# First attention of a two-layer model on eight cores: four PSUM banks for maxima, three for single score tiles, another order of units, and products in pairs

## The chip, the cores and the metric

The kernel runs on all 8 cores of one Trainium2 chip (two dies of four cores). Each core has TensorE (PE), VectorE (DVE), ScalarE (ACT), GpSimd (POOL) and SyncE (SP), which here issues the transfers. The metric is the device time of the slowest core in microseconds (us). Times before are 1341.82, 1346.76 and 1351.0 us, the median 1346.76 us. The profiled execution took 1346.11 us.

## What is computed

Two layers, each an attention and a feed-forward part, with layer norms around each. The change touches the first attention: 2048 tokens, width 256, 16 heads of 16, causal.

```
att = einsum('bhqd,bhkd->bhqk', q, k) / sqrt(HEAD_DIM)
att = where(causal, -1e9, att); att = softmax(att, axis=-1)
out = einsum('bhqk,bhkd->bhqd', att, v)
```

## The kernel before

Each core computes the whole first attention (`narrow_attention`) for all 16 heads, as 8 pairs of heads (`PAIRS`). A **unit** `(p, qi)` is a pair of heads and one of four groups of 512 queries; k numbers the 32 units. The softmax is done in two passes, and the work is a list of steps that `NarrowSteps` writes out once; every engine walks the same list and does what is its own, in that order:

- `X`: scores of 128 queries against up to 512 keys for one head (PE, L1166), only for their row maximum, which DVE reduces (L1277). On the diagonal two small matmuls with an identity add the mask (L1173). 640 of them.
- `R`: the negated maxima of a unit (L1284) are transposed by PE (L1180), split in a high and a low part by ACT (L1239) and DVE (L1290), and written by four small transfers (L1097) as extra rows of the queries, so that the later scores come out with the maximum taken off. 32 of them.
- `H` and `S`: the scores proper of head 1 and head 0, 128 keys by up to 512 queries (PE, L1191). After `S`, ACT takes the exponential of both heads at once, 128x1024 (L1247); POOL clears the triangle on diagonal blocks (L1143). 320 pairs.
- `PV`: a **double step** (two `H`/`S` pairs, jj) times the values, in the four column groups of the array (PE, L1214). 160 of them, each two double steps (`LAG`) after its scores.
- `W`: when a unit's products are done, ACT copies them out (L1254), PE collapses the four groups (L1223), DVE takes the reciprocal of the row sums (L1300) and multiplies (L1302) into V. 32 of them.

`X`, `R` and `W` share a ring of three PSUM banks, `M` (`RING = 3`); scores have two double banks, `S`; products have one bank, `O`. Keys and queries of head 0 lie on partitions 0 to 49, of head 1 on 64 to 113 (`ops.side`), so two matmuls of different heads can run at a time in the two halves of the array, while `PV`, `W` and `R` need all rows. In the steady state a double step reads `X0 H X1 S X0 H X1 S PV`, the digit being the head. Transfers for the pair after next (`ops.load`, two pairs are held) and the rows of the maxima go through SP's queue in the order of the list. The maxima run ahead of the scores: `near`, `done + 6` and `4 * s + 52` set how far, and `LEAD = 5` makes those of a unit ready five double steps before its first score.

The first attention lies between 90 and 603 us of the profiled span. Before it, the projections write q and k to memory (`split_qk`), and SP may issue no row of maxima until those writes have landed (`ops.stored`, L778). After it comes the output projection (L948 and on), behind a barrier.

## Time and profile before

| | us |
|---|---|
| runs: median, lowest, highest | 1346.76, 1341.82, 1351.0 |
| profiled execution, its span on core 5 (slowest) | 1346.11, 1344.4 |
| first attention on core 5 | 90 to 603 |
| busy in the span: PE, DVE, ACT, POOL | 1114.6, 820.2, 650.8, 246.4 |

In the rows below, "busy" is the union of an engine's instructions, so overlapping instructions count once: four maxima of 512 columns, each recorded as 0.68 us, stand as one row of 2.48 us when they follow one another. In a timeline the first column is the start, the second the time from the first start to the last end of the merged instructions, and the brackets tell how long the engine had sat idle and what released it. PEclk is the granted clock of TensorE, 1.00 for 2.4 GHz and 0.50 for 1.2 GHz.

### The profile page before, as it was taken

The page shows a single profiled execution, that of the slowest core. Times are in us where ns is not written, and L with a number is a line of the kernel's source. Part 1 is how long each engine was busy: PE and PEld are TensorE (multiplying, and loading weights), DVE is VectorE, ACT ScalarE, POOL GpSimd, SP SyncE. Part 2 cuts the span into 40 slices and gives each one's busy share as a digit, 9 for nine tenths or more (in the row PEclk, how much of TensorE's full clock was granted, in tenths as well). Part 3 has the DMA queues.
Part 4 walks back from the last instruction along what each step waited for, and adds up shares of the span by engine and source line. Part 5 has one row for each costly group of instructions (what it writes and reads, how often), then busy time and mean ns, then how long its engine had stood idle before and what let it go on. Part 6 is the DMA issues. An engine that isn't in the chain of part 4 may idle for free. (4 is left out here: it accounts for less than half of the span.)

```text
span 1344.4 us, 21240 instructions; the slowest of 8 cores (1329.8 to 1344.4 us)
## 1 busy us (share of the span) xinstructions
PE 1114.6 (83%) x7584; PEld 797.8 (59%) x7584; DVE 820.2 (61%) x1825; ACT 650.8 (48%) x1062; POOL 246.4 (18%) x279
## 2 busy tenths in 40 slices
PE   2926989999999999984699993589999999984886
PEld 2823434344444444434588873478888888874775
DVE  4335687778788787816555557455555555543786
ACT  3401465566666666674522236234435444344444
POOL 2010010101011110102100003242221321201664
PEclk9955698799999999997699996789999999996999
DMA  3891003033030312003110100210111101004840
GB/s 94 201 121 24 1 2 49 9 41 45 6 48 2 49 22 29 2 1 86 24 25 16 25 0 1 55 32 1 32 32 33 32 1 32 17 1 145 228 148 9
DMA packets 38419, 57.93 MB, mean 43 GB/s; under 512 B 9963, under 2 KB 30253, under 8 KB 35885
## 3 DMA queue, kind: packets, MB, share of 16 engines
q1 hardware_dynamic: 38317, 56.57, 19.9%
q8 instruction: 64, 1.05, 0.3%
q14 instruction: 38, 0.31, 0.1%
HBM read 47.57 MB, written 8.72 MB: 42 GB/s over the span
## 5 line engine op out<-in xcount | busy, mean ns | idle before, releaser
L1277 DVE TENSOR_REDUCE n_pieces<-n_M 128x1 f32<-128x512 f32 (+3 forms) x640 | 348.0, 602 | 66.1 <-PE n_M L1166 59.0
L1166 PE MATMUL n_M<-keys,queries 48*128 48x512 f32 (+2 forms) x640 | 246.3, 465 | 59.3 <-DVE n_pieces L1277 26.8
L1191 PE MATMUL n_S<-queries,keys 50*128 50x512 f32 (+2 forms) x640 | 235.2, 452 | 13.7 <-DMA queries<-n_rows 11.5
L1166 PEld LDWEIGHTS n_M<-keys,queries 48*128 48x128 f32 x640 | 117.4, 200 | 202.8 <-DVE n_pieces L1277 142.8
L1247 ACT ACTIVATE N<-n_S 128x1024 f32<-128x1024 f32 (+3 forms) x160 | 141.2, 898 | 76.3 <-PE n_S L1191 74.3
L1247 ACT ACTIVATE X<-n_S 128x1024 f32<-128x1024 f32 (+3 forms) x160 | 140.4, 900 | 77.9 <-PE n_S L1191 76.0
L1191 PEld LDWEIGHTS n_S<-queries,keys 50*128 50x128 f32 x640 | 108.2, 193 | 26.5 <-DMA queries<-n_rows 12.3
L1561 PE MATMUL w_O<-w_rowsH,w_ptH 128*128 128x256 f32 x320 | 96.2, 301 | 3.6 <-DVE w_ptL L1744 2.8
L1637 ACT CAST w_ptH<-w_TR 128x512 fp32r<-128x512 f32 x80 | 46.8, 585 | 103.9 <-PE w_TR L1544 103.9
L1561 PE MATMUL w_O<-w_rowsH,w_ptL 128*128 128x256 f32 x320 | 90.2, 282 | 0.0
L1491 PE MATMUL w_S<-xH,w_reach 128*128 128x512 f32 x256 | 89.0, 399 | 1.4 <-DVE w_reach L1696 1.4
L1561 PE MATMUL w_O<-w_rowsL,w_ptH 128*128 128x256 f32 x320 | 90.1, 282 | 0.0
L1214 PE MATMUL n_O<-X,Y 128*32 128x512 f32 (+3 forms) x640 | 83.0, 569 | 0.0
L1214 PE MATMUL n_O<-N,Y 128*32 128x512 f32 (+3 forms) x640 | 81.2, 561 | 0.0
L1143 POOL TENSOR_SCALAR_AFFINE_SELECT N<-N 128x256 f32<-128x256 f32 x64 | 25.9, 406 | 294.7 <-ACT N L1247 294.7
L1864 POOL TENSOR_TENSOR e_wL<-e_wS,e_wH 128x768 fp32r<-128x768 f32 x33 | 63.3, 1936 | 74.2 <-ACT e_wH L1934 74.2
L1744 DVE TENSOR_TENSOR w_ptL<-w_TR,w_ptH 128x512 fp32r<-128x512 f32 x80 | 55.3, 692 | 31.1 <-ACT w_ptH L1637 30.6
L546 ACT ACTIVATE sg_f<-AB_f 128x512 f32<-128x512 f32 x32 | 19.1, 598 | 100.0 <-PE AB_f L494 100.0
L1561 PEld LDWEIGHTS w_O<-w_rowsH,w_ptH 128*128 128x128 f32 x320 | 60.9, 190 | 7.3 <-DVE w_ptL L1744 7.3
L1173 PE MATMUL n_M<-identB,n_late 64*128 64x64 bf16 x512 | 61.6, 204 | 0.0
L637 DVE TENSOR_TENSOR mid_f<-sg_f,AB_f 128x512 f32<-128x512 f32 x32 | 22.0, 688 | 64.1 <-ACT sg_f L546 63.8
L1561 PEld LDWEIGHTS w_O<-w_rowsL,w_ptH 128*128 128x128 f32 x320 | 61.1, 191 | 0.0
(283 smaller groups left out, 2578.1 us busy)
## 6 DMA issues: line engine op xcount, KB each, us to landing
split_qk<-f_stage SPq DMA_DIRECT2D x32, 256.0 KB, 5.9
e_wS<-in_expert_weights SPq DMA_DIRECT2D x4, 1920.0 KB, 23.8
keys<-split_qk SPq DMA_DIRECT2D x48, 128.0 KB, 6.7
queries<-split_qk SPq DMA_DIRECT2D x48, 128.0 KB, 7.7
X<-in_L_attn_x SPq DMA_DIRECT2D x8, 512.0 KB, 8.0
e_wS<-in_expert_weights SPq DMA_DIRECT2D x2, 1536.0 KB, 13.8
e_gate<-gates SPq DMA_DIRECT2D x4, 704.0 KB, 21.6
queries<-n_rows SPq DMA_DIRECT2D x128, 2.0 KB
```

Of the source, the lines that this page charges most:

```text
L1143: pool.affine_select(out=square, in_=square, compare_op=ALU.is_ge, fill=0.0, base=0, pattern=[[0, 2], [1, P]], channel_multiplier=-1).then ...
L1166: m = pe.matmul(out[:, 0:max(width, 2 * P)], ops.side(queries, h)[:, p % 2, i * P:(i + 1) * P], ops.side(keys, h)[:, p % 2, c * TQ:c * TQ ...
L1173: m = pe.matmul(out[:, at:at + P // 2], late[mine, (h + a) % 2, :], sh.identB[mine, mine], start=False, stop=(a == 1), skip_group_check=True)
L1191: m = pe.matmul(S[:, n % 2, h, at:TQ], ops.side(keys, h, 2)[:, p % 2, j * P:(j + 1) * P], ops.side(queries, h, 2)[:, p % 2, qi * TQ + at:( ...
L1214: m = pe.matmul(O[r:r + 32, at:TQ], vp[:, p % 2, j, h, :], probs[plan.at["S", ("S", k, j)] % len(probs)][:, h, at:TQ], start=(jj == 0 and ...
L1247: act.activation(probs[n % len(probs)][:, :, at:TQ], S[:, n % 2, :, at:TQ], ACT.Exp)\
L1277: dve.tensor_reduce(pieces[:, k % 2, h, i % BQ, c:c + 1], src[:, 0:width], AX.X, ALU.max)\
L1491: m = pe.matmul(out, x, y, start=(n == 0), stop=(n == len(passes) - 1))
L1561: m = pe.matmul(out, x, y, start=(j in (0, LONG, LONG + 1) and k == 0 and i == 0), stop=(j >= LONG - 1 and k == QUAD - 1 and i == 2))
L1637: act.copy(ptH[:, n % PRING, :], src).then_inc(s_high, 1)
L1744: dve.tensor_tensor(ptL[:, n % PRING, :], src, ptH[:, n % PRING, :], ALU.subtract)\
L1864: pool.tensor_tensor(wL[:, e % SLOTS, :], wS[:, e, :], wH[:, e % SLOTS, :], ALU.subtract)\
```

## The change

1. The ring `M` has four banks. Scores have three single banks: ACT takes the exponential of each head by itself, 640 activations of up to 512 columns in place of 320 of up to 1024, and `H` too signals and waits.
2. The products of two double steps stand together: `PV PV`, every other double step.
3. The order of `X` follows a new rule, `goal`: `LEAD` is 4, the rate at most 4.2 a double step (6 for the first four units); `R` of a unit stands three `X` after its last one. The last pair's units run from the longest to the shortest.
4. After `W`, ACT copies the collapsed sums to SBUF (`raw`), which frees the bank; the reciprocal (now from SBUF) stands later (`N`), and POOL does the multiplication into V.
5. Elsewhere: semaphores that nobody needs are gone (`f_go`, `f_ug` without gates, `n_out`), and `Norm.store`, which did nothing here.

```diff
-    LEAD = 5
+    LEAD = 4
-        self.units = [(p, qi) for p in range(PAIRS) for qi in range(NQ)]
+        self.units = [(p, qi) for p in range(PAIRS) for qi in (range(NQ) if p < PAIRS - 1 else reversed(range(NQ)))]
+        def goal(s):
+            return min(len(maxima), max(math.ceil(until[k] - max(0, at - self.LEAD - s) * (6 if k < NQ else 4.2))
+                                        for k, at in enumerate(first)))
+        def some(n):
+            nonlocal done, turned
+            for x in maxima[done:done + n]:
+                steps.append(x)
+                done += 1
+                if turned < len(until) and done >= min(until[turned] + 3, len(maxima)):
+                    steps.append(("R", turned))
+                    turned += 1
+            due = goal(s)
+            if s < len(double):
+                for j in (2 * double[s][1], 2 * double[s][1] + 1):
+                    for kind in ("H", "S"):
+                        some(min(1, due - done))
+                        while kind == "H" and turned <= double[s][0]:
+                            steps.append(("R", turned))
+                            turned += 1
+                        steps.append((kind, double[s][0], j))
+            for k, jj in double[s - self.LAG - 1:s - self.LAG + 1] if s > self.LAG and (s - self.LAG) % 2 else ():
                 steps.append(("PV", k, jj))
...
-    RING = 3
+    RING, SRING = 4, 3
-        S = ctx.enter_context(nc.psum_tensor("n_S", [P, 2, 2, TQ], F32))
+        S = ctx.enter_context(nc.psum_tensor("n_S", [P, SRING, TQ], F32))
...
+                    elif step[0] == "N":
+                        pool.wait_ge(s_inv, k + 1)
+                        pool.tensor_tensor(V[...], raw[:, k % 2, :, :, 0:HD],
+                            inv[:, k % 2].broadcast_to([P, BQ, 2, HD]), ALU.mult).then_inc(s_rows, 1)
...
-                        if h and n >= 2:
-                            pe.wait_ge(s_exp, n - 1)
+                        if n >= SRING:
+                            pe.wait_ge(s_exp, n - SRING + 1)
...
-                        act.activation(probs[n % len(probs)][:, :, at:TQ], S[:, n % 2, :, at:TQ], ACT.Exp)\
+                        act.activation(probs[n % len(probs)][:, h, at:TQ], S[:, e % SRING, at:TQ], ACT.Exp)\
                             .then_inc(s_exp, 1)
+                    elif kind == "W":
+                        act.wait_ge(s_ring, e + 1)
+                        act.copy(raw[:, k % 2], M[:, e % RING, 0:BQ * 2 * VC]...).then_inc(s_raw, 1)
...
-                        dve.reciprocal(inv[:], sums[:, :, :, HD]).then_inc(s_inv, 1)
-                        dve.tensor_tensor(V[...], sums[:, :, :, 0:HD], inv[:]..., ALU.mult).then_inc(s_free, 1)
+                    elif kind == "N":
+                        dve.wait_ge(s_raw, k + 1)
+                        dve.reciprocal(inv[:, k % 2], raw[:, k % 2, :, :, HD:VC]).then_inc(s_inv, 1)
```

**What the order becomes.** First PE at the start of the attention: its last rows ahead of the first scores, before the change. The `X` here are L1166, the first `R` is L1180, the scores are L1191; 24 `X` stand ahead of the scores in all.

```order
L1166 MATMUL n_M<-keys,queries 128x512 x3
L1173 MATMUL n_M<-identB,n_late 128x64 x2
L1166 MATMUL n_M<-keys,queries 128x512
L1173 MATMUL n_M<-identB,n_late 128x64 x2
L1180 MATMUL n_M<-ident,n_negmax 8x128
L1191 MATMUL n_S<-queries,keys 128x512 x2
```

The same place after the change. Both `R` (the lines are now L1176, L1190 and L1201) have gone ahead, the first behind 11 `X` and the second, shown here, behind 27, and 36 `X` stand ahead of the first scores.

```order
L1176 MATMUL n_M<-keys,queries 128x512 x3
L1190 MATMUL n_M<-ident,n_negmax 8x128
L1176 MATMUL n_M<-keys,queries 128x512
L1176 MATMUL n_M<-keys,queries 128x256
L1183 MATMUL n_M<-identB,n_late 128x64 x2
L1176 MATMUL n_M<-keys,queries 128x256
L1183 MATMUL n_M<-identB,n_late 128x64 x2
L1176 MATMUL n_M<-keys,queries 128x512 x4
```

The first products come behind 16 scores in both. Then ACT in the second unit, before: exponentials (L1247), the copy of the products (L1254) and the row split (L1239).

```order
L1247 ACTIVATE N<-n_S 128x1024 x4
L1254 COPY Y<-n_O 128x512
L1247 ACTIVATE X<-n_S 128x1024 x2
L1239 CAST n_rows<-n_M 8x128
L1247 ACTIVATE X<-n_S 128x1024 x2
```

After the change, at the same place: twice the exponentials at half the width (L1256), and the copy of the collapsed sums (L1263), new on ACT, in their middle.

```order
L1256 ACTIVATE N<-n_S 128x512 x8
L1270 COPY Y<-n_O 128x512
L1256 ACTIVATE X<-n_S 128x512 x4
L1263 COPY n_raw<-n_M 128x136
L1256 ACTIVATE X<-n_S 128x512 x4
```

Last, PE in the last pair of heads, before: no `X` is left, and the last `R` (L1180) stands three double steps ahead of its unit's first score.

```order
L1214 MATMUL n_O<-N,Y 32x512 x4
L1223 MATMUL n_M<-n_collapse,Y 128x34 x4
L1180 MATMUL n_M<-ident,n_negmax 8x128
L1191 MATMUL n_S<-queries,keys 128x512 x4
L1214 MATMUL n_O<-N,Y 32x512 x4
```

After the change, in the last pair: `X` are still mixed in, and the `R` (L1190) of the second unit stands three scores ahead of the products (L1222, now eight rows of two double steps), behind which that unit's first score follows at once. It is so for three `R` of this pair. The two `X` with a mask between them are of 256 columns.

```order
L1176 MATMUL n_M<-keys,queries 128x256
L1183 MATMUL n_M<-identB,n_late 128x64 x2
L1190 MATMUL n_M<-ident,n_negmax 8x128
L1201 MATMUL n_S<-queries,keys 128x256
L1176 MATMUL n_M<-keys,queries 128x256
L1183 MATMUL n_M<-identB,n_late 128x64 x2
L1201 MATMUL n_S<-queries,keys 128x256
L1222 MATMUL n_O<-X,Y 32x512 x8
```

## Rows read from the trace of the kernel before

**Rows 1.** Groups by form, 90 to 602 us: busy, mean ns, idle before and releaser.

```profile
L1277 DVE TENSOR_REDUCE n_pieces<-n_M 128x1 f32<-128x512 f32 x448 | 281.3, 682 | 60.2 <-PE n_M L1166 59.0
L1302 DVE TENSOR_TENSOR V<-n_M,n_inv 128x128 f32<-128x128 f32 x31 | 9.0, 291 | 1.1
L1300 DVE RECIPROCAL n_inv<-n_M 128x8 f32<-128x8 f32 x32 | 6.7, 208 | 59.1 <-PE n_M L1223 59.1
...
L1247 ACT ACTIVATE N<-n_S 128x512 f32<-128x512 f32 x16 | 9.6, 597 | 7.5 <-PE n_S L1191 7.5
L1239 ACT CAST n_rows<-n_M 8x128 fp32r<-8x128 f32 x32 | 8.2, 256 | 68.8 <-PE n_M L1180 68.8
```

**Rows 2.** Timeline of one double step: PE, DVE and ACT.

```profile
568.62 0.73 PE L1191 MATMUL n_S<-queries,keys 50*128 50x512 f32 x2
569.15 2.48 DVE L1277 TENSOR_REDUCE n_pieces<-n_M 128x1 f32<-128x512 f32 x4 [0.50 <-PE n_M L1166]
569.42 2.07 ACT L1247 ACTIVATE N<-n_S 128x1024 f32<-128x1024 f32 x2 [1.28 <-PE n_S L1191]
569.90 0.50 PE L1166 MATMUL n_M<-keys,queries 48*128 48x512 f32 x1 [0.32 <-DVE n_pieces L1277]
570.33 1.06 PE L1214 MATMUL n_O<-X,Y 128*32 128x512 f32 x8
571.32 0.50 PE L1166 MATMUL n_M<-keys,queries 48*128 48x512 f32 x1
```

**Rows 3.** Timelines of ACT and PE: instructions of one kind that stand together.

```profile
603.50 1.56 ACT L966 CAST xH<-g_B 128x512 fp32r<-128x512 f32 x3 [2.76 <-PE g_B L948]
...
597.73 1.07 PE L1214 MATMUL n_O<-X,Y 128*32 128x512 f32 x8
598.62 1.47 PE L1214 MATMUL n_O<-N,Y 128*32 128x512 f32 x16
```

**Rows 4.** Timeline of PE: `W` of each pair's last unit, three successive spans between them.

```profile
203.41 1.08 PE L1223 MATMUL n_M<-n_collapse,Y 128*128 128x34 f32 x8
...
268.91 1.08 PE L1223 MATMUL n_M<-n_collapse,Y 128*128 128x34 f32 x8
...
500.89 1.08 PE L1223 MATMUL n_M<-n_collapse,Y 128*128 128x34 f32 x8
...
558.88 1.08 PE L1223 MATMUL n_M<-n_collapse,Y 128*128 128x34 f32 x8
...
600.89 1.05 PE L1223 MATMUL n_M<-n_collapse,Y 128*128 128x34 f32 x8 [0.80 <-ACT Y L1254]
```

**Rows 5.** Timeline of PE: two successive products where no `X` is left.

```profile
592.28 1.06 PE L1214 MATMUL n_O<-N,Y 128*32 128x512 f32 x8
594.11 1.06 PE L1214 MATMUL n_O<-N,Y 128*32 128x512 f32 x8
```

**Rows 6.** Start: SP's wait (us in total, times, longest); timeline of PE and SP.

```profile
SPq L778 <- DMA split_qk<-f_stage: 27.6, 2, 20.8
...
111.28 1.11 PE L1191 MATMUL n_S<-queries,keys 50*128 50x512 f32 x4 [7.70 <-DMA queries<-n_rows]
...
127.97 2.45 SPq L1097 DMA_DIRECT2D queries<-n_rows  x4
131.48 0.90 PE L1191 MATMUL n_S<-queries,keys 50*128 50x512 f32 x2 [3.81 <-DMA queries<-n_rows]
134.02 1.93 PE L1214 MATMUL n_O<-X,Y 128*32 128x512 f32 x8
```

**Rows 7.** Three stretches: busy (count) of PE, PEld, DVE, ACT, POOL; PEclk; DMA share, GB/s.

```profile
134.00:160.00 26.00, 24.79 (x122) 10.36 (x121) 16.39 (x32) 9.60 (x13) 1.62 (x4) 0.54 0.00 0
203.41:268.91 65.50, 61.74 (x423) 28.12 (x422) 46.87 (x96) 37.89 (x48) 7.06 (x17) 0.84 0.19 26
240.00:245.00 5.00, 5.00 (x27) 2.86 (x27) 2.31 (x7) 1.28 (x2) 0.00 (x0) 0.50 0.00 0
```

**Rows 8.** Group of POOL's product of two tensors, whole span.

```profile
L1864 POOL TENSOR_TENSOR e_wL<-e_wS,e_wH 128x768 fp32r<-128x768 f32 x33 | 63.3, 1936 | 74.2 <-ACT e_wH L1934 74.2
```

129 lines of the change are left out of this document (55 added, 74 removed).

## The prediction

> **What bounds the kernel now.** I read the page first (PE busy 83% of the span, DVE 61%), then the groups by form in the first attention, then one double step in the timeline, then the granted clock. The groups show DVE with the 640 maxima as its main work, idle 59 us ahead of them for PE and another 59 us ahead of 32 reciprocals, one wait for each collapse [rows 1]. The timeline shows why neither engine is full [rows 2]: products start at 570.33 and the next `X` at 571.32, so a `PV` holds the array for 0.99 us. DVE starts its first maximum 0.53 us after the first matmuls (568.62 to 569.15), the fourth `X` waits for the first bank of three (0.75 us, to 569.90), and 0.43 us later the next products start. The sum, 0.99 + 0.53 + 0.75 + 0.43, is a double step of 2.70 us. ACT has two exponentials of 1.03 us in it and waits the rest. A whole pair of heads, 20 double steps with four `W` and four `R`, takes 58.0 us at full clock (500.89 to 558.88) [rows 4].
>
> The start is worse. SP waits up to 20.8 us for the writes of `split_qk`, so the first scores come at 111.28 us whatever stands in the list; PE stands 7.7 us there and 3.8 us again for the second unit's rows (131.48), and its first products, at 134.02, take 1.93 us in place of 1.06: half clock [rows 6]. From there to 160 us the granted clock is 0.54 on the mean, so nearly all of it lies at the lower level [rows 7].
>
> **The start.** The gate at 111.28 stays, since `ops.stored` does. In front of it now stand 36 `X` in place of 24. PE was through with its 24 at 103.6 (111.28 less the idle 7.7 [rows 6]); at DVE's 0.60 us each (four in 2.48 us [rows 2], one by itself 0.68 [rows 1]) twelve more end at about 111, so the idle 7.7 us is used. Both `R` lie long before, so the 3.8 us go too. From the gate to the first products there are 16 scores. ACT's spacing for 512 columns comes from three copies of that size standing together: 1.56 us less one duration of about 0.59, halved, is 0.49 us [rows 3]. 16 of them, the narrow ones cheaper, and the two ends give 7.8 us, so the first products start near 119 in place of 134: **-15 us**. PE then has products early, two at a time, so I expect full clock by about 135 in place of 157. What half clock costs: the pair from 203.41 to 268.91 took 65.5 us in place of 58.0 [rows 4]; its mean clock of 0.84 is 2 x 0.16 x 65.5 = 21 us at 1.2 GHz [rows 7], so 7.5/21 = 0.36. 22 us less of that are **-8 us**.
>
> **The steady state, two double steps at a time.** Count from the end of the products, all banks free. The first score starts at 0, its exponential at 0.58 (the pair in [rows 2] ended at 569.35, 0.07 before ACT began; a first matmul takes 0.50). Exponentials follow every 0.49 us and end 0.11 later. With three single banks the eighth score waits for the fifth exponential: 0.58 + 5 x 0.49 + 0.11 + 0.05 = 3.19 us. Then 0.43 to the products. Two products cost 0.89 + 0.99 (597.73 to 598.62 is the spacing of two that stand together [rows 3]), 0.10 us less than apart. Period: 3.19 + 0.43 + 1.88 = **5.50 us** against 2 x 2.70 = 5.40. DVE needs less: the eighth `X` waits for the fourth maximum, 0.53 + 2.48 + 0.07 = 3.08. So four banks for maxima do what they should, and the three for scores put ACT's turn-round in DVE's place: ACT fills 8 x 0.49 = 3.9 us of 5.5 and cannot work on during the products, because only three tiles are in stock.
>
> About half of the groups now begin `X1 H`, two matmuls in the same half of the array, which the order `X0 H` let run together. The first score then starts 0.34 us later (the gap of two in one half), and so does the chain: 5.84 us. The mean over ten groups is +0.27 us each, +2.7 us a pair; groups on the diagonal, with narrower exponentials, give some 0.2 back.
>
> `W` used to hold PE for 1.08 us [rows 4] with DVE waiting. Now it stands in the middle. The fourth score is issued at 1.23 us, `W` ends at 2.7, the fifth exponential starts at 3.23 where it would have at 2.54: +0.7 us, so four `W` give back 4 x 0.4 = 1.6 us a pair. The reciprocal (0.21) and the product into V (0.29) leave DVE [rows 1], where they were followed by idle time anyway. `R` moves little (0.26 us on ACT; one a pair stands right before the products and waits for DVE, +0.6, others are cheaper). Net a pair: 2.7 - 0.2 - 1.6 = +0.9, for six pairs **+5 us**. If the spacing of exponentials were 0.60 (a single one lasts 597 ns [rows 1]), five of them would add 0.55 us a group, +33 us; if scores were never late, DVE's 5.35 us and `W` would give -10 us. The three copies standing together are the nearest row, so I take 0.49.
>
> **The last pair.** It took 42.0 us (558.88 to 600.89 [rows 4]), because twelve double steps had no `X` left and ran at about 1.83 us (592.28 to 594.11 [rows 5]). After the change even a group without `X` takes 5.5 us against 3.7 to 4.6, as the turn-round has nothing to do with `X`. Ten groups, at 5.5 full and 4.7 to 5.1 on the diagonal, with their `W`, come to 52 us. Three `R` of this pair stand just ahead of the products, and their rows must go ACT, DVE, SP, memory: from SP's issue to PE's first score took 3.51 us (127.97 to 131.48 [rows 6]), with 1.5 us ahead of it some 5, of which the products and a score cover 3. Two or three waits of 2 us: 56.5 us and 1.7 in front, **+16 us**. At the end ACT's copy and POOL's product follow each other: POOL takes 1936 ns for 768 columns [rows 8], for 128 about 0.32, with 0.28 for the copy +0.5 us; elsewhere a later double step hides both.
>
> The Trainium skill (GPSIMD Engine Reference, Engine selection) puts two-input work on GpSimd at about twice VectorE's time: 0.58 us for this product in place of 0.32, which would add 0.3 us once and leaves the sum as it is.
>
> **The clock.** The work of an array does not change, but its order gets lumpier: 3.6 us of half-filled waiting matmuls, then 1.9 us of products. Before, the clock sometimes fell in just such places, at 240 us, where PE was busy all along [rows 7]. The two falls of core 5 (7.5 us) belong to its old phase and go, **-7.5 us**. For the new order I put one fall of some 7 us a pair, at 0.36, which is 7 x 2.5 = **+18 us** (0 to +60; the last 30 us, whose groups have no `X`, may well have more than one).
>
> Sum: -15 - 8 + 5 + 16 + 0.5 - 7.5 + 18 = +9. The span is 1344.4 us and 1.7 lie around it; the execution, 1346.1, is 0.7 below the median of the runs. **1355 us.** The removed semaphores are on SP, which waits for others throughout: nothing.
>
> **The rivals.**
> - *The clock holds* (0.23). The same sum without the 18: 1337 us. For it: the same mean filling, and products in pairs keep PE fuller while they last. Against it: the fall at 240.
> - *The pipeline fills* (0.12). Scores are not late, because the clock of ACT and the diagonal leave more room than I count, and DVE's maxima run without a gap: 4.8 + 0.5 = 5.3 us at most, nearer 5.0 with the stock of four banks, with `W` at 0.4 about 53 us a pair: -5 x 7 = -35, 1305 to 1320 us. Against it: three tiles in stock are 1.5 us of ACT's work and the products last 1.88.
> - *The clock swings* (0.18), the slower side. PE at 1.2 GHz for half of 400 us: 200 x 0.36 = 72 us on 1337, 1409 us. It decides (over 1360) from 64 us in all. For it: each product at half clock takes 1.93 us and makes the groups 7.4 us long. The Trainium skill (TensorE: Matmul & The Clock Gate, A second HAM failure mode: psum-queue depth-cycling) tells of a kernel whose small idle times between groups of matmuls make the clock swing; the stretch of 240 us, half clock while PE was busy, agrees with it [rows 7].
> - *Nothing of it shows* (0.05): start and tail alone, within 1%.
>
> **How the numbers follow.** The first case, 1355 us, has 0.42, its own range is 1338 to 1373. Cases of both signs are near, so the range goes from 1325 (most of "the clock holds") to 1385 (the lower half of "swings"). A measurement of this kernel tells about 1% from no change. Faster than 1333: the filled pipeline and a third of the steady clock, 0.20. Slower than 1360: the swing and 0.4 of the first case, 0.36. Between: 0.44.
>
> **What would show it.** The first products near 119 us, at half clock; `W` of the same unit in successive pairs 58 to 60 us apart at full clock; ACT's 512-column exponentials 0.49 us apart with an idle piece at each pair of products; PE's scores released by ACT and not by DVE; waits for the rows' transfers of about 2 us in the last pair; PEclk under 1.00 in slices of the steady state that had it before. The prediction falls if exponentials or scores have another spacing, for the chain counts five of them 80 times, or if the clock keeps its level.

## The result, and the profile after

| | before | after |
|---|---|---|
| median of the fast runs, us | 1346.76 | 1414.81 (1412.86 to 1422.58) |
| profiled execution, slowest core: span, us | 1344.4 (core 5) | 1413.7 (core 0) |
| last `W` of the first attention, us | 600.9 | 667.5 |

The change made the kernel slower: ratio 1.052, 95% interval 1.045 to 1.058. In some executions, of either kernel, the cores of one die show a lower granted clock than the others, as in one of before (1411.86 us), and all medians and ratios in this document are of the other runs, called fast. The forecast was 1355 us, with a range to 1385. Of the 69.3 us between the spans, 66.6 lie in the first attention. The views that show where are the stretches of core 0, columns as in [rows 7] (length, busy time of PE, PEld, DVE, ACT, POOL, then PEclk): all six steady pairs, one of them, the last pair, and the start.

```profile
189.57:598.18 408.61, 394.37 (x2487) 211.11 (x2492) 268.99 (x542) 244.48 (x552) 50.31 (x121) 0.82 0.18 25
189.57:257.85 68.28, 66.22 (x421) 35.51 (x421) 45.45 (x93) 40.63 (x94) 8.76 (x21) 0.83 0.18 25
598.18:667.53 69.35, 62.81 (x336) 29.50 (x337) 19.76 (x44) 35.04 (x81) 8.11 (x20) 0.70 0.00 1
134.00:160.00 26.00, 24.99 (x149) 11.95 (x143) 14.98 (x33) 13.24 (x30) 2.04 (x5) 0.69 0.01 3
```

`W` of the first pair's last unit ends the start: 189.57 us in place of 203.41 [rows 4], so the start gained 13.8. The six steady pairs take 408.6 us where they took 355.5 (203.41 to 558.88 [rows 4]): +53.1. The last pair takes 69.35 us in place of 42.01: +27.3. PEclk says the rest: 0.82 in the steady pairs, where a pair of before took its 58.0 us at full clock, and 0.70 in the last. In the page's 40 slices of 35.3 us the first attention fills the third to the nineteenth; from the sixth to the fifteenth 7 and 9 alternate, and behind them it stays below 9:

```profile
PEclk9956779797979798876779999779999999996899
```

The groups by form, 90 to 670 us, answer to [rows 1]:

```profile
L1293 DVE TENSOR_REDUCE n_pieces<-n_M 128x1 f32<-128x512 f32 x448 | 282.9, 683 | 123.5 <-PE n_M L1176 110.8 <-PE n_M L1183 10.9
...
L1256 ACT ACTIVATE N<-n_S 128x512 f32<-128x512 f32 x224 | 116.9, 606 | 77.4 <-PE n_S L1201 76.9
...
L1152 POOL TENSOR_TENSOR V<-n_raw,n_inv 128x128 f32<-128x128 f32 x32 | 12.9, 402 | 246.4 <-DVE n_inv L1313 246.4
```

DVE's maxima take what they took (282.9 us), but it now stands 123.5 us idle ahead of them, nearly all for PE, in place of 60.2. ACT too waits for PE's scores. POOL's product takes 402 ns.

A group at full clock, on core 0:

```profile
426.99 1.92 PE L1222 MATMUL n_O<-X,Y 128*32 128x512 f32 x16
...
429.62 0.60 ACT L1256 ACTIVATE X<-n_S 128x512 f32<-128x512 f32 x1 [2.24 <-PE n_S L1201]
...
430.25 3.53 ACT L1256 ACTIVATE X<-n_S 128x512 f32<-128x512 f32 x7
...
431.38 0.50 PE L1201 MATMUL n_S<-queries,keys 50*128 50x512 f32 x1
...
431.87 0.50 PE L1201 MATMUL n_S<-queries,keys 50*128 50x512 f32 x1
...
432.36 0.50 PE L1201 MATMUL n_S<-queries,keys 50*128 50x512 f32 x1
...
432.79 1.49 PE L1222 MATMUL n_O<-N,Y 128*32 128x512 f32 x16
```

Products start at 426.99 and again at 432.79, 5.80 us apart. The last scores come every 0.49 us, which is ACT's pace (seven exponentials in 3.53 us). This is the chain that the prediction worked out. Earlier in the same pair two products of the same kind take 3.30 and 3.22 us, half clock, with others between them that take 1.49:

```profile
407.45 3.30 PE L1222 MATMUL n_O<-N,Y 128*32 128x512 f32 x16
...
414.28 1.49 PE L1222 MATMUL n_O<-X,Y 128*32 128x512 f32 x16
...
420.04 3.22 PE L1222 MATMUL n_O<-N,Y 128*32 128x512 f32 x16
```

The first products came when forecast:

```profile
103.60 15.93 SPq L1097 DMA_DIRECT2D queries<-n_rows  x12
...
109.27 0.79 PE L1176 MATMUL n_M<-keys,queries 48*128 48x512 f32 x1
109.30 1.18 PE L1201 MATMUL n_S<-queries,keys 50*128 50x512 f32 x3
...
118.98 2.78 PE L1222 MATMUL n_O<-X,Y 128*32 128x512 f32 x16 [0.47 <-ACT N L1256]
...
126.50 3.23 PE L1222 MATMUL n_O<-N,Y 128*32 128x512 f32 x16
```

The `X` at 109.27 is the 43rd, not the 36th: on every core the trace has 43 of them ahead of the first score, because `goal` looks ahead to the eighth unit too. So the number of 36 that stands in front of the prediction, and in it, is wrong, and PE, busy with `X` until 109.27, does not wait there for the rows.

### The profile page after: what moved, and what is told of

Same layout as the page of the kernel before. It is cut to its first block and busy times, and to the rows that moved or that the text cites. A ratio compares the mean times of both kernels' runs of the same rounds, so it can differ in the third digit from the quotient of the medians.

```text
span 1413.7 us, 21635 instructions; the slowest of 8 cores (1404.0 to 1413.7 us)
## 1 busy us (share of the span) xinstructions
PE 1211.6 (86%) x7576; PEld 880.2 (62%) x7584; DVE 810.6 (57%) x1793; ACT 674.4 (48%) x1414; POOL 260.2 (18%) x311
## 3 DMA queue, kind: packets, MB, share of 16 engines
q8 instruction: 64, 1.05, 0.3%
## 5 line engine op out<-in xcount | busy, mean ns | idle before, releaser
L1201 PE MATMUL n_S<-queries,keys 50*128 50x512 f32 (+2 forms) x640 | 255.4, 484 | 12.8 <-ACT N L1256 5.0
L1176 PE MATMUL n_M<-keys,queries 48*128 48x512 f32 (+2 forms) x640 | 231.8, 479 | 25.6 <-DVE n_late L1278 23.5
L1176 PEld LDWEIGHTS n_M<-keys,queries 48*128 48x128 f32 x640 | 117.5, 218 | 113.7 <-issue 52.2
L1256 ACT ACTIVATE N<-n_S 128x512 f32<-128x512 f32 (+3 forms) x320 | 146.0, 542 | 77.9 <-PE n_S L1201 77.3
L1256 ACT ACTIVATE X<-n_S 128x512 f32<-128x512 f32 (+3 forms) x320 | 147.8, 544 | 66.5 <-PE n_S L1201 64.3
L1201 PEld LDWEIGHTS n_S<-queries,keys 50*128 50x128 f32 x640 | 122.8, 213 | 72.9 <-ACT X L1256 27.2
L1222 PE MATMUL n_O<-N,Y 128*32 128x512 f32 (+3 forms) x640 | 105.8, 765 | 0.4 <-issue 0.4
L1222 PE MATMUL n_O<-X,Y 128*32 128x512 f32 (+3 forms) x640 | 91.0, 666 | 3.3 <-ACT N L1256 3.3
L1873 POOL TENSOR_TENSOR e_wL<-e_wS,e_wH 128x768 fp32r<-128x768 f32 x33 | 63.2, 1931 | 74.9 <-ACT e_wH L1943 74.9
L1570 PEld LDWEIGHTS w_O<-w_rowsH,w_ptH 128*128 128x128 f32 x320 | 60.6, 189 | 7.6 <-DVE w_ptL L1753 7.6
L1570 PEld LDWEIGHTS w_O<-w_rowsL,w_ptH 128*128 128x128 f32 x320 | 60.9, 190 | 0.0
L1570 PEld LDWEIGHTS w_O<-w_rowsH,w_ptL 128*128 128x128 f32 x320 | 60.5, 189 | 0.0
## 6 DMA issues: line engine op xcount, KB each, us to landing
e_wS<-in_expert_weights SPq DMA_DIRECT2D x2, 1536.0 KB, 13.8
```

Of the source, the lines that this page charges most:

```text
L1176: m = pe.matmul(out[:, 0:max(width, 2 * P)], ops.side(queries, h)[:, p % 2, i * P:(i + 1) * P], ops.side(keys, h)[:, p % 2, c * TQ:c * TQ ...
L1201: pe.matmul(S[:, n % SRING, at:TQ], ops.side(keys, h, 2)[:, p % 2, j * P:(j + 1) * P], ops.side(queries, h, 2)[:, p % 2, qi * TQ + at:(qi ...
L1222: m = pe.matmul(O[r:r + 32, at:TQ], vp[:, p % 2, j, h, :], probs[plan.at["S", ("S", k, j)] % len(probs)][:, h, at:TQ], start=(jj == 0 and ...
L1256: act.activation(probs[n % len(probs)][:, h, at:TQ], S[:, e % SRING, at:TQ], ACT.Exp)\
L1570: m = pe.matmul(out, x, y, start=(j in (0, LONG, LONG + 1) and k == 0 and i == 0), stop=(j >= LONG - 1 and k == QUAD - 1 and i == 2))
L1873: pool.tensor_tensor(wL[:, e % SLOTS, :], wS[:, e, :], wH[:, e % SLOTS, :], ALU.subtract)\
```

## The experiments

To read them, one number is needed: what a microsecond at 1.2 GHz costs. "Cold" below is such time, worked out as twice (1 - PEclk) times the length of a stretch, and "at full clock" is the length less 0.36 times that, the prediction's factor. The first experiment tests the factor in one execution. PEclk is printed with two digits, so a cold time read from one row is good to about 1 us in a pair. All ratios are against the kernel before, run in the same session, with 95% intervals; stretches are from `W` of one pair's last unit to the next, on the core named.

**Products single again.** The changed kernel, one line put back.

```diff
-            for k, jj in double[s - self.LAG - 1:s - self.LAG + 1] if s > self.LAG and (s - self.LAG) % 2 else ():
+            for k, jj in double[s - self.LAG:s - self.LAG + 1] if s >= self.LAG else ():
```

> The changed kernel with one edit undone: the products follow each double step singly, in the place of the old list, while banks, unit order, start and the split of W stay new. Theory (the clock): two products together leave long stretches of half-filled matmuls between them, in which the granted clock falls; a pair of heads takes 68.2 us at a mean clock of 0.82. Apart, the clock should go back to 0.9 or more in the steady pairs, the period to 58 to 60 us, and the whole to about 1345 to 1360 us. First rival (three banks for scores hold the kernel at any clock): ACT's turn-round stays, the period stays above 65 us and the whole above 1395 us. Second rival (the new order of units and the last pair carry the loss): at least 25 of the 66 us stay, 1375 us or more, with steady pairs near 58 us.

Measured: 1410.1 us, 1.047 (1.044 to 1.051). Two steady pairs and the last one, core 0:

```profile
311.69:370.54 58.85, 56.59 (x423) 28.40 (x422) 45.46 (x92) 40.24 (x92) 8.67 (x21) 1.00 0.20 28
246.37:311.69 65.32, 63.64 (x422) 32.72 (x421) 45.59 (x92) 40.55 (x92) 8.67 (x21) 0.86 0.18 26
560.10:635.63 75.53, 65.51 (x332) 28.77 (x329) 18.93 (x42) 34.84 (x79) 8.07 (x20) 0.64 0.00 1
```

The same instructions take 58.85 us at full clock and 65.32 with PEclk 0.86, that is 18.3 us cold: 6.47 / 18.3 = 0.35 a cold microsecond. The factor holds, and the clock alone explains the spread of these pairs. The second rival came nearest: steady pairs near 58 us at full clock, and most of the loss still there. The theory had half of it, as the clock in the steady pairs did get better (0.74 to 1.00 on the eight cores, 0.82 before the edit), but the last pair became worse, 54 us cold, and the sum stayed: 1410.1 and 1414.8 us, with intervals that overlap.

**Products together on the old kernel.**

```diff
-            if 0 <= s - self.LAG < len(double):
-                k, jj = double[s - self.LAG]
+            for k, jj in double[s - self.LAG - 1:s - self.LAG + 1] if s > self.LAG and (s - self.LAG) % 2 else ():
```

> The kernel before with one edit of the change alone: the products of two double steps stand together; three banks for maxima, two double banks for scores, the old start and order stay. Theory (the clock): grouping the products alone makes the granted clock swing; mean clock in the steady pairs 0.85 or less, a period of 64 us or more in place of 58.0, the whole 1385 to 1410 us. Rival (the split of the banks does it): the clock stays near 0.95 in the steady pairs and the whole within 15 us of 1349 us. The extra wait itself is small: two products together are 0.1 us shorter than apart, and the scores ahead of them wait for exponentials as before.

Measured: 1459.1 us, 1.085 (1.082 to 1.088). A steady pair and the last one, core 3:

```profile
340.54:408.82 68.28, 63.03 (x421) 29.61 (x421) 46.21 (x97) 38.37 (x49) 7.12 (x17) 0.85 0.18 24
613.62:666.31 52.69, 44.91 (x294) 18.92 (x295) 14.90 (x32) 32.50 (x40) 4.80 (x12) 0.87 0.00 1
```

By itself the pairing costs more than the whole change did, and more than was expected. This core has 20.5 us cold in a pair that had none, and 60.9 at full clock in place of 58.0. The cores that set the time are worse off: on core 6 the steady pairs take 74.7 to 75.1 us at PEclk 0.73, that is 41 us cold.

**Zeros ahead of each X**, a full-height bf16 matmul into the bank that `X` overwrites (and, in the last pair, one ahead of each `H` behind the last `X`; that part of the edit is left out here).

```diff
+                        pe.matmul(out[:, 0:2 * P], sh.zeros[:, 0:P], sh.zeros[:, 0:2 * P], start=True, stop=True)
```

> The changed kernel with matmuls that add work to the array and no result: ahead of each X a matmul of zeros, 128 rows by 256 columns in bf16, into the bank that X then overwrites, and in the last pair, where no X is left, one that adds zeros to the open accumulation ahead of each H. The order and every wait stay. It parts the clock from the structure. Theory (the clock is the loss, the banks and waits cost almost nothing): the granted clock stays at 1.0 through most of the steady pairs and the period falls from 68.2 to 60 us or less although PE has 8.6 us a pair more to do; the whole 1335 to 1360 us. Rival (structure: the turn-round of three banks, X1 ahead of H, late rows): the clock rises but the period stays at 65 us or more and the whole at 1390 us or more.

Measured: 1792.6 us, 1.330. Both sides of the expectation had the granted clock rise, and it fell to 0.78. The timeline, core 1:

```profile
400.59 0.40 PE L1177 MATMUL n_M<-zeros 128*128 128x256 bf16 x1
...
400.91 0.79 PE L1178 MATMUL n_M<-keys,queries 48*128 48x512 f32 x1
...
400.92 0.58 PE L1206 MATMUL n_S<-queries,keys 50*128 50x256 f32 x1
401.63 0.10 PEld L1177 LDWEIGHTS n_M<-zeros 128*128 128x128 bf16 x1 [0.44 <-DVE n_pieces L1299]
```

`X` and `H` run together, but the next two come only 1.05 us later (from 400.59 to 401.64), with the zeros' weights loaded after 0.44 us of waiting for DVE to free the bank, where at the same half clock they come 0.42 us apart in the changed kernel (406.03 and 406.45). So the matmul over all rows takes overlap away, and the experiment does not part clock and structure. It also shows that more rows of the array in use do not by themselves keep the clock up. A later experiment keeps to half the rows.

**Three banks for maxima, four for scores.** `RING, SRING = 3, 4`.

> The changed kernel with the banks dealt out otherwise: three for maxima and four for scores, the list unchanged. Rival (three single banks for scores are the bound): the eighth score of a group no longer waits for the fifth exponential but for the fourth, 0.49 us a group less, 5 us a pair, and the idle time behind the products shrinks; whole 1365 to 1385 us with the clock about as low as it is. Theory (the clock): the array's work stays as clumped, the clock stays near 0.82 in the steady pairs, and DVE's three banks now hold X: the whole 1395 to 1425 us.

Measured: 1441.0 us, 1.070 (1.067 to 1.072). Core 3, a steady pair and the last:

```profile
338.37:410.03 71.66, 69.12 (x422) 34.00 (x421) 45.56 (x93) 41.33 (x93) 8.71 (x21) 0.81 0.18 24
621.25:684.25 63.00, 54.56 (x337) 26.05 (x337) 20.02 (x44) 33.99 (x81) 7.97 (x20) 0.77 0.01 1
```

The whole is longer than either side expected. A fourth bank for scores, taken from the maxima, shortens only the last pair (52.4 us at full clock against 54.6), where few maxima are left; the steady ones are longer (61.8 against 59.6) and colder. Whether three score banks bound the steady pairs this run cannot tell, since it gave the maxima one bank less in the same step; the banks alone, below, say that they allow 55.3 us with single products.

**The list alone, and the banks alone.** Both have single products. The first is the old kernel with the new list, the second the new banks, exponentials and split `W` with the old list, to which only the steps `N` are added.

> The kernel before (three banks for maxima, two double banks for scores, VectorE's W) with the new list alone, its products single: the start with 36 X, the last pair's units from the back, every X one place earlier. With the products single and the new banks the kernel took 1410 us, its last pair 70 to 84 us in place of 42, its steady pairs 58.8 us at full clock and 65.3 with 17.9 us at 1.2 GHz. Theory A (the single banks for scores spread the array's work so thin that the clock falls, above all where X is missing): with double banks back, the last pair is under 48 us and the whole 1325 to 1350 us. Theory B (the list: units from the back, few X in the last pair): the last pair stays above 60 us and the whole above 1370 us.

> The changed kernel with the old list, products single: only four banks for maxima, three for scores with an exponential each, and W over ACT and POOL are left of the change. Theory A (the banks): the last pair above 60 us with the clock low, steady pairs between 59 and 66 us, the whole 1390 to 1430 us. Theory B (the list): steady pairs 58 to 60 us, the last pair under 50 us, the whole 1335 to 1365 us.

Measured: the list alone 1460.4 us, 1.086 (1.076 to 1.096); the banks alone 1350.3 us, 1.002 (0.998 to 1.006). The list alone, two steady pairs on core 4:

```profile
263.54:327.86 64.32, 62.08 (x423) 28.45 (x421) 47.18 (x96) 37.73 (x48) 7.09 (x17) 0.92 0.21 30
327.86:397.98 70.12, 67.73 (x424) 32.32 (x422) 47.45 (x96) 38.18 (x48) 7.09 (x17) 0.82 0.18 25
```

The banks alone, a steady pair and the last, core 0:

```profile
315.00:370.33 55.33, 54.18 (x423) 27.35 (x422) 45.00 (x93) 40.17 (x92) 8.67 (x21) 1.00 0.23 30
536.25:603.56 67.31, 62.55 (x288) 23.91 (x286) 12.60 (x27) 34.91 (x77) 6.49 (x16) 0.62 0.00 1
```

With the banks alone neither theory held. The steady pairs take 55.33 us where the kernel before took 58.0, at full clock on every core, six times. The loss is in the last pair: 56.4 to 67.8 us, 21 to 51 of them cold, where the kernel before had none. With the list alone theory B held. The new list costs 2.6 us a pair even at full clock (60.6 against 58.0) and makes the clock fall in every steady pair of every core, by 10 to 85 us cold; on the new banks it costs 58.85 - 55.33 = 3.5 us, with falls.

**Pairing on the new banks with the old list.**

> The changed kernel's banks with the old list and only the products standing together in it. With the products single this kernel took 1351 us: steady pairs 55.3 us, never under full clock. The old kernel with products together took 1464 us. Theory (products together alone make the clock fall, whatever the banks): the steady pairs take 64 us or more with 15 us or more at 1.2 GHz, the whole 1395 to 1420 us. Rival (with four banks for maxima the array's work stays dense enough, and it is the new list that loses): steady pairs 55 to 58 us at full clock, the whole 1345 to 1365 us.

Measured: 1366.8 us, 1.016 (1.011 to 1.020). Core 0, two steady pairs:

```profile
255.23:312.48 57.25, 55.97 (x421) 30.56 (x421) 44.81 (x93) 39.82 (x94) 8.72 (x21) 0.97 0.22 29
312.48:371.22 58.74, 57.28 (x421) 30.86 (x422) 44.82 (x93) 39.85 (x94) 8.72 (x21) 0.94 0.21 28
```

56.0 to 56.2 us at full clock: pairing costs 0.8 us a pair and, on this core, 3 to 7 us cold, on others up to 14. The rival was nearly right. Seven of the eight combinations are now measured (medians in us, from several sessions, with the ratio to the kernel before in the same one; the eighth was not tried). "Banks" means all of points 1 and 4 of the change:

| banks, list | products single | products together |
|---|---|---|
| old, old | 1346.8 (before) | 1459.1 (1.085) |
| old, new | 1460.4 (1.086) | - |
| new, old | 1350.3 (1.002) | 1366.8 (1.016) |
| new, new | 1410.1 (1.047) | 1414.8 (1.052, after) |

Both the list and the pairing lose, each by itself, and on the old banks more than the whole change; the new banks soften both. The losses do not add: with the new banks and the new list in place, the pairing adds nothing clear of the noise.

**What in the list it is.** Four kernels with the new banks and single products. First every score again behind an `X` of the other half of the array (on the changed list), then the last pair's units in the natural order (on the changed list), then the first with `R` at the head of a double step, then the first with `LEAD = 5`.

```diff
-            due = goal(s)
+            due = goal(s) + goal(s) % 2
```

> The changed kernel with single products (1410 us: steady pairs 58.8 us at full clock, 65.3 us with 17.9 us cold) and one more edit: the number of X due at each double step is rounded up to an even one, so that every score again follows an X of the other half of the array (X0 ahead of H, X1 ahead of S) and none of the same half. Theory (same halves): at full clock a steady pair goes back to 55 to 56 us as with the old list, and the clock falls less often; the last pair stays as it is with the units from the back, 70 us or more; the whole 1370 to 1385 us. Rival (it is the place of R and W or the uneven number of X that costs the 3.5 us a pair): steady pairs stay at 58 us or more and the whole above 1395 us.

```diff
-        self.units = [(p, qi) for p in range(PAIRS) for qi in (range(NQ) if p < PAIRS - 1 else reversed(range(NQ)))]
+        self.units = [(p, qi) for p in range(PAIRS) for qi in range(NQ)]
```

> The changed kernel with single products (1410 us, last pair 70 to 84 us) and the last pair's units in the natural order again. With the old list and the same banks the last pair takes 56 to 67 us, 49 us of it worked out for full clock. Theory (the reversed order costs 10 us or more there): last pair 56 to 68 us, the whole 1395 to 1402 us. Rival (the order of units is indifferent, the missing X do it): last pair above 70 us, the whole within 5 us of 1410 us.

```diff
-                if turned < len(until) and done >= min(until[turned] + 3, len(maxima)):
+                if ahead and turned < len(until) and done >= min(until[turned] + 3, len(maxima)):
...
+            while turned < len(until) and done >= min(until[turned] + 3, len(maxima)):
+                steps.append(("R", turned))
+                turned += 1
```

> As the kernel with single products and an even number of X at each double step (1379 us, steady pairs 58.2 us at full clock), but with each R at the head of a double step, behind the products, as in the old list, and no longer between an X and a score. Theory (R in the middle holds PE until DVE has done the last maxima, with the scores behind it): the steady pairs go from 58.2 to 55.3 to 56 us, the whole 1355 to 1368 us. Rival (R's place is indifferent, and the uneven number of X, six in one double step and two in another, costs it): steady pairs stay at 57.5 us or more, the whole within 6 us of 1379 us.

> The changed kernel with single products and an even number of X at each double step (1379 us, steady pairs 58.2 us at full clock), and every X and with it every R one double step earlier (LEAD of 5 in place of 4). Theory (the rest is the late rows): PE no longer waits for the rows' transfers in steady pairs, which take 56.4 to 57.2 us at full clock, 1.0 to 1.8 less; the whole 1368 to 1376 us, since the last pair with its units from the back stays. Rival (it is R's own place between an X and a score): steady pairs stay at 58 us or more.

Measured, in this order: alternating halves 1364.3 us (two runs), 1.013 (1.008 to 1.018); natural order of units 1398.1 us, 1.042 (1.034 to 1.049); `R` at heads 1424.8 us (two runs), 1.058 (1.050 to 1.067); `LEAD = 5` 1355.7 us, 1.009 (1.006 to 1.012). First the alternating halves, core 3, a steady pair and the last one, then the same with `LEAD = 5`:

```profile
294.02:352.20 58.18, 56.87 (x424) 27.86 (x422) 44.95 (x92) 40.70 (x92) 8.68 (x21) 1.00 0.20 29
529.47:600.64 71.17, 61.24 (x332) 26.10 (x329) 18.94 (x43) 34.65 (x79) 8.07 (x20) 0.69 0.00 1
```

```profile
297.23:355.22 57.99, 56.26 (x423) 27.72 (x421) 45.57 (x93) 40.57 (x92) 8.67 (x21) 1.00 0.23 30
527.83:591.02 63.19, 55.69 (x324) 23.55 (x321) 16.50 (x39) 34.17 (x79) 8.07 (x20) 0.76 0.00 1
```

With the halves alternating, five of the six steady pairs take 58.2 us at full clock on seven of the eight cores. At full clock that is only 0.7 us a pair less, 4 us in all, so nearly all of the 46 us that this edit gave came through the clock. It is not the order `X1 H` alone: rounding up also changes how many `X` a double step has (once a pair six and once two, where the changed list has five three times and one once). Each side of the expectation had half: the clock as the theory, the 58 us as the rival.

The natural order of units gave 12 us in the whole, as the theory said, but not where it said. At full clock the last pair takes 51.6 in place of 55.9 us (core 0), yet it runs colder (76.3 us at PEclk 0.55, 75.5 at 0.64), and on the mean of the cores it is 74.9 in place of 76.0 us. Of the 16 us that the mean core ends its attention earlier in the profiled execution, 11.5 lie in the first six pairs, where both kernels have the same list. So these 12 us are not shown to come from the order of units.

Earlier maxima (`LEAD = 5`) take 8 us out of the last pair, 3 of them at full clock; its scores had waited 3.2 us for late rows on core 3, now 0.2. `R` at heads stands later still and made it worse, through the clock, although a steady pair at full clock is again 58.7 us (core 4); neither side expected that. PE's scores waited for the rows' transfers, between 200 and 540 us, that is in steady pairs (core 0; us in total, times; five waits, each counted for the matmul and for its weights)

```profile
  DMA queries<-n_rows: 15.2, 10
```

and not once with the old list. But `LEAD = 5`, with 1.6 us of such waits on core 3 in place of 6.0 (counted in the same way), leaves five of the six steady pairs at 58.0 us, as the rival said: late rows are not what is left of the 2.9 us to 55.3.

**An uneven number of X.** The kernel with the best list, told below (old list, new start, new banks: steady pairs 55.3 us) with six `X` in one double step of a pair and two in another, as the list with alternating halves has. The text of the expectation gives that to the new list; the changed kernel itself has five and one.

```diff
-            goal = min(len(maxima), max(near[-1], min(4 * s + 52, done + 6)))
+            goal = min(len(maxima), max(near[-1], min(4 * s + 52 + 2 * (s > 17 and (s + 1) % 20 < 10), done + 6)))
```

> The new banks with the old list and the new start (1337 us, steady pairs 55.3 us at full clock, DVE idle 5.9 us a pair ahead of its maxima) and one edit: once a pair six X stand in a double step, and ten double steps on only two, as the new list has them; four in all others as before. Theory (DVE is the bound of the steady pairs, and two X in a double step starve it, while the four banks cannot take the six in stock): steady pairs 57.5 to 58.5 us at full clock, 16 us in all, 1350 to 1358 us if the clock holds. Rival (the mean of four is what counts): steady pairs within 0.7 us of 55.3, the whole within 5 us of 1337 us; the 2.9 us then belong to the places of R and W.

Measured: 1343.0 us, 0.997 (0.993 to 1.000). Core 5, a steady pair:

```profile
304.25:360.86 56.61, 54.98 (x424) 27.18 (x422) 45.22 (x93) 40.42 (x92) 8.67 (x21) 1.00 0.21 30
```

1.3 of the 2.9 us, less than the theory said and more than the rival. Where the loss of the changed list shows is DVE's idle time ahead of the maxima, one steady pair, core 3: 12.9 us in the kernel with alternating halves, and 5.9 in the one with the banks alone.

```profile
L1293 DVE TENSOR_REDUCE n_pieces<-n_M 128x1 f32<-128x512 f32 (+3 forms) x80 | 43.5, 601 | 12.9 <-PE n_M L1183 6.9 <-PE n_M L1176 5.8
```

```profile
L1283 DVE TENSOR_REDUCE n_pieces<-n_M 128x1 f32<-128x512 f32 (+3 forms) x80 | 43.1, 600 | 5.9 <-PE n_M L1166 5.4 <-PE n_M L1173 0.2
```

That is 7.0 us more for a pair that is 2.9 us longer, so part of it only moved there from other instructions. The other 1.6 us are open.

**Alternating halves in the changed kernel itself**, with its products in pairs.

> The changed kernel with one edit: the number of X due at each double step is rounded up to an even one, so that a score always follows an X of the other half of the array. Products stay in pairs, units from the back, R in the middle. The changed kernel: steady pairs 68.2 us with 23.9 us at 1.2 GHz, 59.7 worked out for full clock. Theory (X1 ahead of H empties half the array, and with products in pairs that is where the clock falls): cold time per steady pair under 10 us, pairs 59 to 63 us, the whole 1370 to 1390 us. Rival (the pairing of the products makes it swing by itself with this list): 20 us or more cold a pair, pairs 66 us or more, the whole 1400 us or more.

Measured: 1421.0 us, 1.057 (1.048 to 1.065). Core 0:

```profile
186.16:255.36 69.20, 67.78 (x422) 34.76 (x421) 45.80 (x95) 41.27 (x94) 8.75 (x21) 0.81 0.19 26
390.71:458.82 68.11, 66.81 (x422) 34.72 (x421) 45.44 (x93) 40.88 (x94) 8.75 (x21) 0.82 0.18 25
```

The rival held: 24 to 26 us cold in these two pairs. With products in pairs and the new list the clock falls whatever the halves do.

**The start alone, and with W split.** The old kernel with 36 `X` ahead, both first `R` among them; and the same with `W` over ACT, DVE and POOL.

```diff
-        done, turned, before = 0, 0, 0
+        done, turned, before = 36, 2, 0
+        steps += maxima[:11] + [("R", 0)] + maxima[11:27] + [("R", 1)] + maxima[27:36]
```

> The kernel before with the new start alone: 36 X ahead of the first scores in place of 24, with both first R among them; from there the old list, banks and W. The prediction gave the start 15 us for the first products (119 in place of 134 us) and 8 for an earlier full clock, and 12 X fewer later are about three double steps at 0.87 us less. Theory: first products at 118 to 121 us, the whole 1322 to 1335 us (ratio 0.985 or less). Rival (the cold stretch just moves, X missing later slow the last pair): 1340 to 1352 us.

> As the last one, with W also split over ACT (copy), DVE (reciprocal) and POOL (product); three banks for maxima, two double banks for scores, products single. W held PE for 1.08 us with DVE behind it; a copy of 0.27 us on ACT in place of reciprocal and product on DVE (0.2 + 0.3 us) shortens what the next X waits for, so some 0.5 us for each of 32 W: 10 to 16 us under the last kernel, 1310 to 1325 us. Rival (W is waited for by its matmuls and ACT's copy of the sums, not by DVE's part): the same as the last kernel within 5 us.

Measured: 1345.2 us, 0.999 (0.995 to 1.002), and 1338.3 us, 0.994 (0.991 to 0.998). Their steady pairs take 58.0 and 57.9 us, so splitting `W` is worth nothing in them; the 7 us in the whole are near what the two intervals leave open, and less than was expected (10 to 16). The start alone brought the first products to 114 to 120 us and yet nothing in the whole, the rival's time but not its reason: on core 2, the slowest, four of six steady pairs now lose the clock (60.6 to 65.7 us). One of them:

```profile
377.40:443.00 65.60, 61.57 (x423) 28.12 (x421) 46.83 (x96) 37.85 (x48) 7.06 (x17) 0.84 0.19 26
```

Whether the earlier start is the reason is not shown, as the kernel before has such falls on some cores too [rows 4, rows 7].

**Old list, new start, new banks.**

> The changed kernel's banks, exponentials and split W with the old list and the new start (36 X ahead, both first R among them). Banks alone: 1351 us, steady pairs 55.3 us, first products at 130 us, last pair 67 us with 51 us cold. Theory: first products near 119 us, steady pairs 55.3 us at full clock, so 10 us off: 1338 to 1344 us. Rival (three double steps fewer with X lengthen the cold last pair by what the start gives): 1346 to 1354 us.

Measured: 1333.4 us, 0.990 (0.987 to 0.994). The last pair on core 1 and, in the same execution, on core 3:

```profile
521.60:588.93 67.33, 62.61 (x288) 23.90 (x286) 12.61 (x27) 34.92 (x77) 6.48 (x16) 0.62 0.00 1
```

```profile
512.92:561.76 48.84, 42.27 (x288) 18.05 (x286) 12.61 (x26) 34.57 (x77) 6.48 (x16) 1.00 0.00 1
```

48.84 us at full clock, 67.33 with PEclk 0.62: 18.5 / 51.2 = 0.36 again. The whole is under the theory's, and below the kernel before.

**Matmuls that nobody reads**, of `X`'s size, in the half that the next score does not use, where the last twelve double steps have no `X`.

```diff
+                    new = new or [("Z", k, j, 0, 0), ("Z", k, j, 0, 1)] * (s > 9)
                     steps += new[:1] + [("H", k, j)] + new[1:2] + [("S", k, j)]
...
+                    if kind == "Z":
+                        pe.matmul(slot(step), ops.side(queries, h)[:, p % 2, 0:P], ops.side(keys, h)[:, p % 2, 0:TQ],
+                                  start=True, stop=True).then_inc(s_ring, 1)
```

> The new banks with the old list and the new start (1337 us; last pair 48.8 us at full clock on one core and 56 to 67 us with 20 to 51 us at 1.2 GHz on the others) and, in the last twelve double steps, where no X is left, an extra matmul of X's size ahead of each score in the other half of the array, whose result nobody reads. No wait of another engine changes. Theory (the last pair loses to the clock): it takes 48 to 51 us on every core, all at full clock, and the whole falls by 8 to 15 us to 1322 to 1330 us. Rival (three banks and ACT's turn-round hold it whatever the clock): last pair above 55 us, the whole 1335 us or more.

> The changed kernel itself with extra matmuls of X's size, read by nobody, ahead of each score of the last pair that has no X ahead of it. The last pair took 69.4 us on the slowest core, 41 us of it at 1.2 GHz; at 0.36 us lost per such us 54.6 are left for full clock. Theory (the excess is the clock): last pair 54 to 60 us with under 12 us cold, the whole 9 to 15 us under 1414, so 1399 to 1405 us. Rival (the order of units and the rows' waits): last pair 65 us or more, the whole within 4 us of 1414 us. The six steady pairs stay at 68.2 us in both.

Measured: on the last kernel 1317.0 us, 0.976 (0.969 to 0.984), the fastest of all and faster than both kernels of the case, by 16 us more than the banks and the start (8 to 15 were expected); on the changed kernel itself 1414.9 us, 1.050 (1.045 to 1.056). The last pair of the first, core 2, and of the second, core 0:

```profile
519.41:568.87 49.46, 47.64 (x335) 22.62 (x334) 12.60 (x26) 34.56 (x77) 6.49 (x16) 1.00 0.00 1
```

```profile
594.42:657.82 63.40, 57.08 (x374) 30.53 (x373) 19.82 (x44) 34.90 (x81) 8.10 (x20) 0.87 0.01 1
```

On the old list the last pair takes 49.5 us on all eight cores, none of it cold, with 48 matmuls more; without them it took 48.8 to 67.3. Nothing else was changed, so here the clock is shown as what made the last pair long, and the extra matmuls as what held it. Why they hold it is not shown. They fill the other half of the array, but they also fill time in which PE stood idle: at full clock PE is busy 42.27 of 48.84 us without them and 47.64 of 49.46 with them. In the changed kernel they take the last pair from 69.35 us (PEclk 0.70) to 63.40 (0.87), 60.9 to 65.4 on the cores, where 54 to 60 were expected. The whole does not follow: over the runs the mean core is 3 us faster and the slowest is not. In the profiled execution that is core 7, where the stretch from 110 to 190 us ran at PEclk 0.66 (0.74 on core 0 of the changed kernel) and the first pair ended at 193 us. So the clock is shown as the cause of 6 us of the last pair here, and the whole decides nothing.

## Why the prediction was wrong

The side was wrong, and with it the size: the time was 60 us over the forecast and 30 over the range. Its third rival, *the clock swings*, had 200 us at 1.2 GHz and 1409 us, at a chance of 0.18; measured are 184 us and 1415.

- **The start, -15**: the number is right, by luck. First products at 118.98 us (119 forecast), 118.5 on core 5, whose rows stand in front (134.02 there). But 43 `X` stand ahead of the scores and not 36. At the 0.60 us each that the prediction took, 19 more would have ended at 115 us. The scores began at 109.30 (108.85 on core 5), since on core 5 the first `X` starts 2.7 us earlier than before (87.57, 90.28) and the 43 come 0.51 us apart. From the first score to the products it took 9.7 us in place of 7.8. The misses cancel.
- **Full clock earlier, -8**: wrong. The clock came up near 123 us and fell again; from 134 to 160 us PEclk is 0.69 (0.54 before). The whole start gained 13.8, not 23. That products come early does not keep the clock up.
- **Steady pairs at full clock, +0.9 a pair**: measured +1.5. Six pairs in 408.6 us have 23.9 us cold each (the rows print 0.82 and 0.83; in between lies 0.825), 143 in all, which gives (408.6 - 0.36 x 143) / 6 = 59.5. The chain is there: exponentials 0.49 us apart, a group of 5.80 us (5.50 and 5.84 forecast), the last scores at ACT's pace. But the reason was misplaced. The text put ACT's turn-round, from three single score banks, in DVE's place. The banks alone gained 2.7 us a pair; the list cost 3.5 and the pairing 0.7. The order `X1 H` had 2.7 us in the sum; taking it out gave 0.7, with the places of other `X` changed by the same edit. That `X` do not come evenly cost 1.3 us in one list, and no step of the prediction looked at it. 1.6 us of the 3.5 are open.
- **The last pair, 56.5 us**: 54.6 at full clock, near it, but not with the waits that the text had. It counted two or three of 2 us for the rows' transfers. There is one, and it stands in the pair ahead of it:

```profile
589.46 0.50 PE L1201 MATMUL n_S<-queries,keys 50*128 50x512 f32 x1 [2.11 <-DMA queries<-n_rows]
```

  In the last pair of cores 0 and 3 only a load of weights waits 0.2 us for rows, and PE 1.6 us for the maxima of an `R`. What was missing is 41 us cold, 15 us more.
- **The clock, +18**: this step failed. One fall of 7 us a pair was taken, on the ground that the kernel before fell now and then at such places; the new order has 23.9 us cold in each of six pairs and 41 in the last. At 0.36 us each that is 0.36 x (143 + 41) = 66 us, in place of 18. The price per cold microsecond was right (0.35 and 0.36 measured inside single executions), the amount was not. The 66 us lie just outside the 0 to +60 that the text gave this term, and its value of 18 stood near the lower end. The old falls (-7.5) did go.
- **POOL's product, 0.32 us**: 402 ns, between the row's estimate and the 0.58 that follow from the Trainium skill (GPSIMD Engine Reference, Engine selection). Nobody waits for it in the steady pairs, so it moves nothing there.

With these values the terms are: start -13.8, six pairs +9.0 at full clock and +51.6 cold, old falls -7.5, last pair +12.6 at full clock and +14.8 cold. They must add up to the 66.6 measured in the attention, since each stretch is split in two with the factor of 0.36; the split is an estimate, the lengths are measured. 2.7 us of the span lie behind it and were not followed.

Why did the clock fall? Shown is where: there is more cold time with products in pairs (20.5 and 41 us a pair on the old banks, where there was little), with the new list (10 us a pair and more), and where `X` is missing and scores go one by one through three banks (last pair, up to 51 us). Alternating halves, with the other places of `X` that come with them, remove nearly all steady falls where products are single; and matmuls without a reader remove those of the last pair on the old list. What these orders have in common is argued, not shown. The prediction's reading is a lumpy order, with stretches of half-filled matmuls between full-height products. Against a simple form of it stands the run with zeros, which put more full-height matmuls in and was colder. For idle time as the reason speaks the last pair, where even at full clock PE is idle for 6.6 of 48.84 us; against it speak the steady pairs, where PE is busy 394.37 of 408.61 us, and the stretch of 240 us in the kernel before, busy 5.00 of 5.00 at half clock [rows 7]. The Trainium skill (TensorE: Matmul & The Clock Gate, A second HAM failure mode: psum-queue depth-cycling) tells of a kernel in which small idle times of PE between groups of matmuls make the clock swing. This trace agrees that the clock swings between its two levels; the stretch of 240 us, which the prediction took as agreeing with it, shows half clock without an idle time. The colder kernel is also the one whose PE is busier over the whole span (86% at a mean clock of 0.86, 83% at 0.92 before), so the busy share alone did not tell which kernel would lose its clock.

## What to carry to other kernels

Before moving matmuls, read the granted clock stretch by stretch, and not only whether PE is busy: here orders of the same matmuls took 55.3 us a pair at full clock or 68.3 with a third of it cold. Change one thing of such an order at a time, since a gain (the banks, 2.7 us a pair) can be buried under a loss elsewhere, and give the term of the clock its own range from the worst case up. Check where in time a difference lies before giving it to an edit: part of it can stand where both kernels are the same. Where PE has little to do in a stretch, matmuls in the idle half, with no reader, can be cheaper than the clock they save.

## What the runs showed of the hardware that was not expected

- The clock fall repeats. In the changed kernel most steady pairs on every core take 68.2 to 68.3 us; with the new banks, the old list and single products every one takes 55.3. In between, the new list with single products gives 58.8, 60.0 and 65.3 us on one core in one execution.
- A matmul ahead of each `X` makes the kernel slower by 378 us (1793 in place of 1415), while extra half-height ones in the idle half cost 0.6 us in a last pair of 48.8.
- Cores with the same program and the same data sizes differ by 16 us at the end of the first pair (171.5 and 187.5 us in the fastest kernel), nearly all of it clock. From 110 to 170 us the two have about 5 and 49 us cold, which at 0.36 is 16 us:

```profile
110.00:170.00 60.00, 58.95 (x437) 28.16 (x436) 52.08 (x107) 41.66 (x94) 8.27 (x20) 0.96 0.01 2
```

```profile
110.00:170.00 60.00, 59.44 (x323) 29.89 (x323) 39.53 (x81) 31.25 (x68) 5.11 (x13) 0.59 0.01 2
```

The slowest core sets the time, so this start is what is left to gain.
